# Four expert banks, one dequantisation stream, no bias or fp32 low-rank matmuls

### Which function is being tuned?

```python
xn = layernorm(x)
# s: a linear "attention" and a gated FFN, every weight dequantised, + low rank
lin(x, W, A, B) = x @ W.T + (x @ A.T) @ B.T
attn = (lin(xn, q) + lin(xn, k) + lin(xn, v)) / 3
x1   = xn + lin(attn, o)
h    = silu(lin(x1, gate)) * lin(x1, up)            # inner width 1792
s    = x1 + lin(h, down)
# g: 2 of 3 experts for each batch, chosen by the router's logits of its first token
scores   = softmax([xn, ratio] @ gate_w + gate_b)   # ratio: text / vision mean of |xn|
moe      = sum over i in (0, 1) of top_val[i] * (act_j(xn @ w1[j] + b1[j]) @ w2[j] + b2[j])
out = x + s * silu(moe)
```

### What was edited?

Its parts:

- The tiles of all four expert runs go through one ring of four PSUM banks in place of two and two. The fp32 copies of the activations have three buffers instead of two.
- The second weight of an expert is split at tiles 1 and 2 in place of tile 0.
- The transposes of batch 1's tokens come one tile later, and its router comes at tile 4 of the second expert run in place of tile 1.
- The matmuls that add b2 are left out. The four rows b2[j] are loaded once, spread over all partitions, and VectorE adds them, weighted by the token's two shares, to the mixed expert output in the last FFN group (two additions for each token tile), ahead of the gate's silu. The additions of the saved output to x move to a later place in the chunk.
- The low-rank matmuls of the attention weights are fp16, with their high and low parts stacked on the partitions.
- The dequantisation steps of C's 16 pieces and of the nine pieces of units 0 to 2 are one sequence, dealt out over the expert tiles, C's four tiles and x1's sixteen by one list of counts.
- C takes banks 4, 5, 0, 1 and x1 banks 2 to 5. x1 starts when the parts of C it reads are there, and the first gate matmuls wait for the first chunk of x1 alone.

```diff
+ACT_BUFS = 3
+TILE_BANKS = 4
...
-        VEC_ATTN = dealt(VEC_ATTN, ATTN_WEIGHTS)
-        SCA_ATTN = followed(SCA_ATTN, VEC_ATTN)
+        SLOT_STEPS = [0, 0, 0, 0, 0, 1, 2, 0, 4, 3, 3, 0, 2, 2, 3, 2,
+                      2, 2, 0, 1, 5, 0, 0, 2, 3, 3, 2, 0, 0, 1, 2, 3,
+                      3, 0, 0, 2, 0, 2, 3, 3, 4, 0, 4, 0, 1, 4, 4, 4,
+                      3, 2, 0, 2, 3, 3, 3, 2, 3, 3, 3, 3, 2, 3, 3, 3,
+                      4, 5, 4, 4, 1,
+                      3, 3, 3, 2, 3, 3, 3, 3, 2, 3, 3, 3, 3, 2, 3, 1]
+        VEC_FIRST = dealt(VEC_FIRST, SLOT_STEPS)
+        SCA_FIRST = followed(SCA_FIRST, VEC_FIRST)
...
-                            act.wait_ge(pre_ps, 8 * n + t + 1)
-                            act.wait_ge(hmix_ready, 8 * n + t + 1)
-                            nc.scalar.activation(act32[:, t % 2, :], ps[:, PRE + t % 2, :], func,
+                            act.wait_ge(pre_ps, m + 1)
+                            if m >= ACT_BUFS:
+                                act.wait_ge(hmix_ready, m - ACT_BUFS + 1)
+                            nc.scalar.activation(act32[:, m % ACT_BUFS, :], ps[:, g % TILE_BANKS, :], func,
...
-                            if t == 0:
+                            if t == 1:
                                 act.wait_ge(w_in[1], 16 * n + 16)
                                 w_high(1)
...
+            def add_b2(c, batch, tiles, last):
+                gate = last_g if last else fin_g
+                for s in tiles:
+                    t = SPC * c + s
...
+                    vector.scalar_tensor_tensor(gate[:, s, :], b2rows[:, 2 * batch, :], b2coef[:, 0, col(t, 1)], gate[:, s, :],
+                                                ALU.mult, ALU.add).then_inc(b2_half[last], 1)
+                for s in tiles:
...
+                    vector.scalar_tensor_tensor(gate[:, s, :], b2rows[:, 2 * batch + 1, :], b2coef[:, 1, col(t, 1)], gate[:, s, :],
+                                                ALU.mult, ALU.add).then_inc(b2_added[last], 1)
...
                     if new is None:
-                        for s in FINAL_AT[last][v]:
+                        add_b2(c, batch, BIAS_AT[last][v], last)
+                        if isinstance(c, int) and not last:
+                            add_b2(c + 1, batch, (v - 1,), True)
+                        for s in BASE_AT[last][v]:
                             base(c, s, last)
...
-                mm(ps[:, ABA + (k == 3), :], lb[p0:p0 + rows, n * P:(n + 1) * P], la[p0:p0 + rows, :], start=True,
-                   stop=True).then_inc(aba_ps, 1)
+                if k == 0:
+                    mm(ps[:, ABA, :], lora[:, 0, rows], lora[:, 2, :], start=True, stop=False)
+                    mm(ps[:, ABA, :], lora[:, 0, rows], lora[:, 4, :], start=False, stop=True).then_inc(aba_ps, 1)
+                else:
+                    mm(ps[:, ABA + 1, :], lora[:, 3, rows], lora[:, 1, :], start=True, stop=True).then_inc(aba_ps, 1)
...
-                    pe.wait_ge(act_ready, 8 * n + t + 1)
+                    g = 16 * n + t
+                    tile_free(g - TILE_BANKS)
...
-                    if n == 1 and t == 1:
+                    if n == 1 and t == 0:
+                        transpose(NST - 1)
+                    if n == 1 and t == 4:
+                        pe.wait_ge(xt_lo, NST)
                         strengths(1)
                         for u in range(HALF, NST):
                             router(u)
...
-                    mm(ps[:, OUT + s % 2, :], ones16[0:33, :], b2p[0:33, slot, :], start=True, stop=False)
...
-                    if n == 0:
-                        transpose(HALF + s)
+                    if n == 0 and s:
+                        transpose(HALF + s - 1)
...
-            pe.wait_ge(x1_ready, 4 + 16)
+            pe.wait_ge(x1_ready, KT)
             gate_up(0, 0, 0)
+            pe.wait_ge(x1_ready, 4 * KT)
```

More of the change, by code:

```diff
@@ L45 @@
 SLOTS = 8
+ACT_BUFS = 3
+TILE_BANKS = 4
+ATTN = 4 * KT
+FIRST_UNITS = 3
 ROT = 5
@@ L239, in build @@
         b1_in = [sem(f"b1_in{r}") for r in range(2)]
-        b2_in = [sem(f"b2_in{r}") for r in range(2)]
-        b2_hi = sem("b2_hi")
-        b2_ready = sem("b2_ready")
+        b2_in = sem("b2_in")
+        b2_half = [sem(f"b2_half{last}") for last in range(2)]
+        b2_added = [sem(f"b2_added{last}") for last in range(2)]
+        lora_in = sem("lora_in")
+        lora_hi = sem("lora_hi")
+        lora_ready = sem("lora_ready")
         pre_ps = sem("pre_ps")
@@ L325, in build @@
         SCA_SEQ += [(2, HIGH)]
-        VEC_UNIT0 = dealt(VEC_SEQ, (5, 4, 5, 3, 7))
-        SCA_UNIT0 = followed(SCA_SEQ, VEC_UNIT0)
-        VEC_UNIT = {n: dealt(VEC_SEQ, [1] * n) for n in (3, 4, 8)}
+        VEC_UNIT = {n: dealt(VEC_SEQ, [1] * n) for n in (3, 4)}
         SCA_UNIT = {n: followed(SCA_SEQ, VEC_UNIT[n]) for n in VEC_UNIT}
[L333 to L339, removed]
@@ L352, in build, with has_lora @@
-        STACK_AT = {(2, 1): 0, (2, 3): 1, (2, 11): 2, (3, 3): 3}
+        BIAS_AT = [{1: (), 2: (0, 1, 2, 3), 3: ()}, {1: (3,), 2: (), 3: ()}]
+        GATE_AT = [{1: (), 2: (0, 1, 2, 3), 3: ()}, {1: (0, 1, 2, 3), 2: (), 3: ()}]
+        BASE_AT = [{1: (), 2: (), 3: (0, 1, 2, 3)}, {1: (), 2: (0, 1, 2, 3), 3: ()}]
+        def has_lora(q):
+            return q >= ATTN or q % 4 in (0, 3)
+        VEC_FIRST, SCA_FIRST = [], []
+        PIECES = ATTN + 3 * FIRST_UNITS
+        for q in range(PIECES + 1):
+            after = [(q - 1, n) for n in ((SCALE, LORA, LOW) if q > ATTN else (SCALE, LORA))] if q else []
+            if q == PIECES:
+                VEC_FIRST += after
+                SCA_FIRST += [(q - 1, HIGH)]
+                break
+            VEC_FIRST += [(q, 1)] + after[0:1] + [(q, 2)] + after[1:2] + [(q, 3), (q, 4)] + after[2:3] + [(q, 5)]
+            SCA_FIRST += [(q, e) for e in range(NTERM)] + ([(q - 1, HIGH)] if q > ATTN else [])
@@ new lines, in build @@
+        MOE_TILES = 16 * 2 * B
+        SLOT_STEPS = [0, 0, 0, 0, 0, 1, 2, 0, 4, 3, 3, 0, 2, 2, 3, 2,
[5 rows of a table added]
+        assert sum(SLOT_STEPS) == len(VEC_FIRST)
+        VEC_FIRST = dealt(VEC_FIRST, SLOT_STEPS)
+        SCA_FIRST = followed(SCA_FIRST, VEC_FIRST)
+        LORA_AT = {}
+        lora_slot = {q: j for j, steps in enumerate(VEC_FIRST) for q, n in steps if n == LORA and has_lora(q)}
+        for q, j in lora_slot.items():
+            before = lora_slot.get(q - 2 if q - 2 >= ATTN else q - 4 if q < ATTN else None, -3)
+            LORA_AT.setdefault(max(j - 2, min(before + 2, j - 1)), []).append(q)
@@ L433, in _ @@
             load_w(j, 0, 1)
-            load_b2(j, 0)
+            for i in range(4):
+                sp.dma_start(lora_raw[i], lora_attn[:, i, :]).then_inc(lora_in, 16)
             load_x(6)
@@ L462, in _, with load_unit @@
             load_scales_o(3)
-            sp.wait_ge(amerged, 4 * 4 + 4)
-            sp.wait_ge(b2_ready, 2 * B)
-            with sp.Fori(0, UNITS) as u:
-                for k in range(3):
[L468 to L473, removed]
+            def load_unit(u, k):
+                sp.dma_start(codes[:, k, :], unit_codes[col(u, 1), k, :, :].rearrange("a p c -> p (a c)")).then_inc(ucodes_in[k], 16)
+                for half in range(2):
+                    sp.dma_start(scl[64 * half:64 * half + 64, k, :],
+                                 unit_scales[col(u, 1), k, half, :].to_broadcast([64, PC])).then_inc(uscl_in[k], 16)
+            for k in range(3):
+                sp.wait_ge(amerged, ATTN if k == 2 else ATTN - 3 + k)
+                load_unit(0, k)
+            with sp.Fori(0, UNITS - 1) as u:
+                for k in range(3):
+                    sp.wait_ge(usum, 3 * u + k + 4)
+                    load_unit(u + 1, k)
             sp.wait_ge(c_ready, KT)
@@ L488, in store @@
                              source[:, s, :]).then_inc(stored[s], 16)
+            sp.wait_ge(x1_ps, 16)
+            for n in range(2 * B):
+                j = sp.value_load(idx[0:1, n:n + 1], min_val=0, max_val=E - 1)
+                sp.dma_start(b2rows[:, n, :], b2[bass.ds(j, 1), :].to_broadcast([P, D])).then_inc(b2_in, 16)
             for s in range(SPC):
@@ L517, in _ @@
             gp.wait_ge(raw_zero, 1)
-            for q in range(4):
+            for q in range(3):
                 gp.dma_start(raw[32 * q:32 * q + R, :], lora_units).then_inc(raw_in, 16)
             with gp.Fori(0, B) as b:
-                gp.wait_ge(out1_read, 8 * b + 16)
+                gp.wait_ge(out1_read, 8 * b + 8)
                 gp.dma_start(m_store[bass.ds(b, 1), :, :, :].rearrange("a s p d -> p (a s) d"), mix).then_inc(mix_stored, 16)
@@ L640, in _ @@
                         act.wait_ge(out_ps, 8 * n + s + 1)
-                        nc.scalar.activation(mix[:, s, :], ps[:, OUT + s % 2, :], ACT.Copy,
+                        nc.scalar.activation(mix[:, s, :], ps[:, g % TILE_BANKS, :], ACT.Copy,
                                              scale=coef[:, b:b + 1, 0, s]).then_inc(out0_read, 1)
```

(159 more changed lines are left out.)

285 lines of the change are left out of this document (116 added, 169 removed), and 3 rows, old and new, of the table ATTN_WEIGHTS.

### Where does the old version spend its time?

How to read it: one execution, slowest core, us unless ns; L and a number is a source line. 1 busy time by engine, 2 the same in 40 slices (tenths; PEclk the granted TensorE clock), 3 DMA queues, 4 the chain that set the end, 5 groups by cost and what they waited for, 6 DMA issues and landing times.

```text
span 768.8 us, 11229 instructions
## 1 busy us (share of the span) xinstructions
PE 724.6 (94%) x3514; PEld 331.9 (43%) x3514; DVE 538.9 (70%) x927; ACT 402.0 (52%) x655; POOL 10.0 (1%) x11
## 2 busy tenths in 40 slices
PE   3799799979999899999999999999999999999997
PEld 3344343323344444445544444444444444444443
DVE  7795558696777899577678677767767676145757
ACT  5577739555763577457656636435455362122222
POOL 0000400000000000000000000000000000000000
PEclk9999979999999999999999999999999999999999
DMA  7720192412101522112121211111111240023332
GB/s 239 229 73 15 26 148 85 150 58 81 29 27 49 198 57 81 56 52 58 55 82 47 65 55 33 49 55 55 55 45 38 55 136 0 1 110 128 87 113 110
DMA packets 30293, 59.29 MB, mean 77 GB/s; under 512 B 4840, under 2 KB 4968, under 8 KB 29808
## 3 DMA queue, kind: packets, MB, share of 16 engines
q1 hardware_dynamic: 29072, 52.87, 21.7%
q0 software_dynamic: 1184, 5.96, 3.4%
HBM read 50.43 MB, written 8.39 MB: 77 GB/s over the span
## 4 chain that ended last, share of the span: by engine, by line
PE 85%; DVE 8%; issue 2%; ACT 2%; DMA 1%; DVEq 0%; SPq 0%; ACTq 0%
PE ps L1156 26%; PE ps L1157 26%; PE ps L1158 26%; PE ps L1282 1%; PE ps L1247 1%; DVE suma L876 1%; PE ps L1194 1%; PE ps L1325 1%; DVE reg_b L914 1%; PE ps L1265 1%; DMA reg_b<-in_x 1%; PE ps L1170 1%; DVE stack L925 1%; ACT reg_b L559 1%; DVE bst L760 1%
## 5 line engine op out<-in xcount | busy, mean ns | idle before, releaser
L548 ACT ACTIVATE term<-codes,tbias 128x512 f32<-128x512 int32 x290 | 190.3, 714 | 15.3 <-DMA codes<-in_unit_codes 11.8
L1156 PE MATMUL ps<-reg_b,reg_c 128*128 (+1 forms) x448 | 169.8, 379 | 1.6 <-DVE reg_b L1069 1.6
L1157 PE MATMUL ps<-reg_b,reg_c 128*128 (+1 forms) x448 | 169.8, 379 | 0.0
L1158 PE MATMUL ps<-reg_b,reg_c 128*128 (+1 forms) x448 | 169.8, 379 | 0.0
L876 DVE SCALAR_TENSOR_TENSOR suma<-term,suma 128x512 f32<-128x512 f32 x174 | 119.4, 686 | 22.1 <-ACT term L548 18.9
L1077 DVE SCALAR_TENSOR_TENSOR reg_d<-ps,reg_d 128x512 f32<-128x512 f32 x56 | 38.6, 690 | 112.9 <-PE ps L1158 106.1
L684 ACT ACTIVATE reg_d<-reg_d 128x512 f16<-128x512 f32 x56 | 35.4, 631 | 113.3 <-DVE reg_d L1077 113.3
L1156 PE MATMUL ps<-reg_c,reg_d 128*128 128x512 f16 x224 | 84.9, 379 | 0.0
L1157 PE MATMUL ps<-reg_c,reg_d 128*128 128x512 f16 x224 | 84.9, 379 | 0.0
L1158 PE MATMUL ps<-reg_c,reg_d 128*128 128x512 f16 x224 | 84.9, 379 | 0.0
L680 ACT ACTIVATE reg_d<-ps 128x512 f32<-128x512 f32 x56 | 33.3, 594 | 76.2 <-PE ps L1158 76.1
(11 more groups left out here) (157 smaller groups left out, 897.7 us busy)
## 6 DMA issues: line engine op xcount, KB each, us to landing
codes<-in_unit_codes SPq DMA_DIRECT2D x42, 256.0 KB, 2.7
scl<-in_unit_scales SPq DMA_DIRECT2D x84, 128.0 KB, 2.9
reg_b<-in_w SPq DMA_DIRECT2D x7, 1024.0 KB, 7.6
codes<-in_attn_codes SPq DMA_DIRECT2D x16, 256.0 KB, 3.0
m_store<-reg_c POOLq DMA_DIRECT2D x2, 2048.0 KB, 8.9
reg_c<-in_x SPq DMA_DIRECT2D x3, 1024.0 KB, 9.1
reg_e<-m_store SPq DMA_DIRECT2D x12, 256.0 KB, 5.0
reg_e<-in_x SPq DMA_DIRECT2D x12, 256.0 KB, 5.2
```

The source lines that it names most:

```text
L548: nc.scalar.activation(term[:, e, :], codes_k, ACT.Relu, bias=tbias[:, ws, e:e + 1], scale=NF4_TERMS[e][0] * (WS if ws else 1.0)).then_inc ...
L1156: mm(dst, stationary(0), moving(0), start=first, stop=False)
L1157: mm(dst, stationary(0), moving(1), start=False, stop=False)
L1158: return mm(dst, stationary(1), moving(0), start=False, stop=last)
```

### How fast was the old version?

| what | value |
|---|---|
| time, median of 3 runs | 770.15 us (768.42 to 771.0) |
| the profiled execution: own time, span | 770.49 us, 768.8 us |
| TensorE matmul busy | 724.6 us, 94% of the span |
| VectorE busy | 538.9 us, 70% |
| ScalarE busy | 402.0 us, 52% |
| fp32 matmuls of C (L1282), busy | 14.4 us |
| chain of waits by engine | TensorE 85%, VectorE 8%, issue 2%, ScalarE 2%, DMA 1% |

### What was predicted before the run?

TensorE was taken to bound the kernel where the change acts. The terms summed as 14 + 14 + 6 − 2 = 32 us less, giving 738 us, with a range of 724 to 757 us.

### Did it help?

Faster: a run takes 2.6% less time than it did.

The changed kernel takes 748.72 us (median of 4 runs, 748.51 to 752.25) against 769.28 us before on the same chip: a ratio of 0.974, 95% interval 0.971 to 0.978, about 20.6 us less. The profiled execution took 748.9 us with a span of 747.2 us.

A forecast was written before the change was run, and what follows sets the result against it.

The forecast's parts named there:

- That TensorE sets the pace up to x1: From the first expert matmul at 28.12 us to 323.73 us, the chain of waits runs on TensorE, 295.6 us in all.
- The count of the loss: On TensorE up to x1: some 60 us beyond the matmuls' even pace and the other counted work are loss, of three kinds.
- The bias matmuls: In the experts: leaving out 32 bias matmuls at 0.216 us each saves 6.9 us on the chain of waits.
- The low-rank matmuls in fp16: On TensorE's chain: 12 fp16 matmuls take 2.6 us in place of 9.8 us, 7.2 us less.
- Stops and low clock under the experts: In the expert runs: four banks, later splits and later transposes take back 12 to 15 us of TensorE's stops and low clock.
- The stretch from 160 to 180 us: Under the experts: TensorE busy 15.01 us at clock 0.83, because the two-bank ring drains while ScalarE and VectorE split weights.
- The later transposes: Under the experts: with four banks and later splits, they share in taking back 12 to 15 us.
- C, x1 and the first gate matmuls: From C to the FFN's start: moved dequantisation steps and no gate wait for all of x1 save 5 to 6 us.
- the eleven moved steps: Eleven VectorE dequantisation steps of 0.69 us go from C and x1 into the experts, part of 5 to 6 us saved.
- the other cause that was named: At the FFN's start: the first gate matmuls no longer wait for all of x1, part of 5 to 6 us saved.
- 32 additions in the last group: In the last FFN group: 22 us of VectorE work enters where it has room for most, so 2 us are lost.
- The predicted way to slower: VectorE already paces the expert stream, and 22 us in the last group delay hidden products: about 780 us; slower 0.07.

### Why was the prediction right in direction and range, and which terms missed?

738 us were predicted with a range of 724 to 757, and 748.7 were measured: 32 us less were forecast, and 20.6 us less came. The main cause of the outcome: TensorE was freed of matmuls and stops from the experts to x1, which brought the FFN 34.3 us forward (323.73 to 289.40 us in the two traces), and the last FFN group gave 12.7 us of it back, because the new order of VectorE's queue there frees TensorE's banks later and leaves more work behind the last product. With the b2 additions left out, and the gate's silu and the additions of the saved output to x (the base steps) at their old places, the kernel took 736.9 us.

- *That TensorE sets the pace up to x1, and that 34 us are to be won there.* Right in sum: 14 + 14 + 6 = 34 against 34.3 us. That the sum fits is luck: the terms inside were not right, and their errors cancel. The count of the loss was also too high. The 323.73 us that the prediction took for the end of x1 are low-rank matmuls 10.5 us into the FFN; x1 had ended where the first gate matmul starts, at 313.20 us, so about 50 us were loss and not 60.
- *The bias matmuls, 32 × 0.216 = 6.9 us.* Too small. With a 33-row matmul put back into each w2 tile the kernel took 760.7 us, 12.0 us more. The term was taken at the mean pace of the FFN's matmuls, while the starts in the kernel before showed 3.01 us from tile to tile with it (124.94 to 127.95 us): 0.31 us ahead of the 33-row matmul and 0.32 behind it, in place of 0.216. The Trainium skill, page "TensorE: Matmul & The Clock Gate", section "Why this matters for your kernels", says that a single matmul with a contraction of 32 takes as long as one with 128. The trace, with 33 rows, agrees for the record itself (0.39 us beside 0.38), but the longer distances to both neighbours double what it costs (0.42 us in place of 0.216).
- *The low-rank matmuls in fp16, 7.2 us.* Near. In the kernel before, the seven places with fp32 low-rank matmuls (one of them holds two) take 9.1 us from start to start; the twelve fp16 ones take 2.6 us now, 6.5 us less. This is read from the two traces and was not run by itself.
- *Stops and low clock under the experts, 12 to 15 us.* Too large for the ring: with TensorE held to two tiles ahead in place of four the kernel took 755.3 us, so the depth is worth 6.6 us. The stretch from 160 to 180 us was also read wrongly. Its longest stop, 3.63 us, is no draining ring: by the trace, an fp32 low-rank matmul of the attention weights (170.74 us) waits there for VectorE's low-rank addition. Behind it the granted clock is 0.50 from 170 to 174 us, the lower level of 1.2 GHz. With two tiles ahead in place of four the clock stays at 1.00 from 120 to 220 us, so it is not the ring's depth that removed that stop. The later transposes, counted in the same term, show no gain: the second half of the first expert run took 32.4 us before (53.40 to 85.75) and takes 32.4 now (52.03 to 84.39), though eight bias matmuls (8 × 0.42 = 3.4 us) are gone from it. TensorE waits 8.1 us there and just after for VectorE's low halves of the tokens, against 2.0 us before.
- *C, x1 and the first gate matmuls, 5 to 6 us.* Right in size (63.7 to 57.7 us from C's first matmul to the first gate matmul), and wrong in one of its two causes. With the dequantisation steps dealt out as before, that stretch takes 58.0 us and the kernel 750.1 us, so the eleven moved steps are worth nothing here. The five stops of TensorE that are gone held 5.2 us, and 1.65 us of them were the first gate matmul's wait for all of x1, the other cause that was named.
- Of the 34.3 us about 31 are so accounted for (12.0, 6.5, 6.6 and 6.0). Which of the remaining moves gives the last 3 us was not measured. The two traces show stops that changed besides: the router of batch 1 waits 2.9 us in place of 6.9, the low-rank matmuls none in place of 5.0, and the transposes 8.1 in place of 2.0, together 2.9 us less.
- *32 additions in the last group, 2 us.* This is the step that failed: 12.7 us. The room that the prediction counted, VectorE idle on average, was there; the queue's order used it badly. Without the additions but with the gate's silu and the additions to x in their new places, the kernel still took 746.7 us: 9.8 us of the loss are the places alone, 2.9 us the additions on top. What the prediction put at nothing is the new places of the other steps; the additions by themselves are near its 2 us. In each of the first three chunks all four pairs of base steps (5.3 us) stand right ahead of the reads that free the output banks. The reads so begin 7.3 us (in the third chunk 8.8 us) behind the third hidden product, VectorE's silu-times-up of a unit, in place of 4.7, and TensorE waits for them (7.3 us in all, none before). In the last chunk four pairs in place of one, 4 us more, stand between the last hidden product and the end. The Trainium skill, page "PSUM — Partial Sum Buffer", section "Engine vs sequencer instructions", says that VectorE's queue is strictly first in, first out. The trace agrees: the first read started behind the last step of the pairs ahead of it (669.67 and 669.06 us), while TensorE stood.
- The places were not free to choose. With the additions, the gate's silu and the base steps moved one unit earlier the kernel took 743.5 us, which gives back 5 of the 12.7 us: there the additions wait for the saved output's loads (0.5 to 1.1 us at a tile), and in the third chunk, which holds 14 additions, VectorE's steps follow one another almost without a gap. Whether another order with the additions reaches the old pace was not tried. The additions of b2 put a step of some 5 us between a load and the silu, and the rest moved back by a unit.
- The predicted way to slower had two parts. VectorE already pacing the expert stream did not come: VectorE reached 19.08 of the 20 us from 160 us on, with TensorE at full busy time and full clock. The hidden products of the last group being delayed chunk by chunk did come, by 2.4 us in each of the first two chunks and 4.0 in the third, for the places more than for the additions.

### What carries over to other kernels?

Work that moves from a busy engine to one with idle time is priced by what then stands behind it in that engine's queue: look for the steps that free PSUM banks or end the kernel, and count how many instructions the new order puts ahead of them, not the mean busy share. Price a matmul of another shape by the distance between the starts of its neighbours, with and without it, and not by the pace of the common one. And check the terms of a sum one by one: here the total for the first stage was right while two of its terms were off by 5 us or more in opposite directions.

### What did the runs show of the hardware that was not expected?

A single 33-row fp16 matmul of 512 columns between 128-row ones cost 0.42 us (starts 0.31 to 0.32 us apart on both sides, against 0.216), in the kernel before and in the run with such matmuls put back alike.
